# Products of a zeroed tile in three gaps of TensorE in the head of an attention and mixture-of-experts kernel

## The diff under test

A tile `idle` of 128 x 256 float32 is set to zero by DVE ahead of its first statistics. TensorE waits for that once, and at the start of steps -6, -4 and -2 it multiplies the tile by itself, 5, 5 and 12 times, into the bank `bank_st[0]`, which nothing reads before step 0 writes it. These products wait for nothing else. What was in those steps follows them.

```diff
+        idle = sb("idle", [P, T])
...
+        KEEP = {-6: 5, -4: 5, -2: 12}
...
+            nc.vector.memset(idle[:], 0.0).then_inc(s_idle, 1)
             for n in range(2):
                 stats(n, n + 1)
                 scales(n)
...
             pe.wait_ge(s_wd, 32)
 
+            pe.wait_ge(s_idle, 1)
...
             def step(at):
                 even = at.r % 2 == 0
+                for _ in range(KEEP.get(at.r, 0)):
+                    nc.tensor.matmul(bank_st[0][:, 0:T], idle[:, 0:P], idle[:], start=True, stop=True)
                 if at.r == -3:
```

More of the change, by code:

```diff
@@ L298, in xattn_moe @@
         s_beff = sem("s_beff")
+        s_idle = sem("s_idle")
         s_wx = sem("s_wx")
```

## The program it belongs to

```python
# x: (64, 64, 256), ctx: (64, 64, 256); 8 heads of 8 channels
def xattn(x, c, Wq, bq, Wk, bk, Wv, bv, Wo, bo):
    q = rotary(split_heads(Wq @ x + bq)); k = rotary(split_heads(Wk @ c + bk)); v = split_heads(Wv @ c + bv)
    p = softmax(q @ k.T / sqrt(8))
    return Wo @ merge(p @ v) + bo
x = x + xattn(layernorm(x), ctx_2048, ...)
x = x + moe_ffn(layernorm(x), ...)        # 16 experts, top 2, and a shared expert
```

## Baseline

| | before |
|---|---|
| median of 3 runs | 742.0 us (741.65 to 743.3) |
| the profiled execution's own time | 743.83 us |
| its span | 741.0 us |
| PE busy | 703.9 us (95%) |
| DVE busy | 602.5 us (81%) |
| ACT busy | 467.3 us (63%) |
| share of the chain that ended last: PE | 80% |
| the same: DVE | 11% |
| mean granted clock of TensorE | 0.995 |

### Its profile

How to read it: one execution, slowest core, us unless ns; L and a number is a source line. 1 busy time by engine, 2 the same in 40 slices (tenths; PEclk the granted TensorE clock), 3 DMA queues, 4 the chain that set the end, 5 groups by cost and what they waited for, 6 DMA issues and landing times.

```text
span 741.0 us, 19366 instructions
## 1 busy us (share of the span) xinstructions
PE 703.9 (95%) x6067; PEld 509.9 (69%) x6067; DVE 602.5 (81%) x1594; ACT 467.3 (63%) x1086; POOL 422.4 (57%) x752
## 2 busy tenths in 40 slices
PE   4699999999999999999999999999989999999995
PEld 2466666666667666676666666766668878888884
DVE  7689999899899899989989998998847535466666
ACT  4167677777777777777767777777762255555540
POOL 3454566555667667656666766673356036565652
PEclk9999999999999999999999999999999999999997
DMA  5666544455564665555555555455166435678774
GB/s 170 180 170 180 164 115 117 128 139 140 152 169 133 175 174 143 148 142 136 138 147 142 138 154 139 127 140 152 57 200 216 131 105 169 215 248 282 249 241 145
DMA packets 98545, 118.75 MB, mean 160 GB/s; under 512 B 14348, under 2 KB 82703, under 8 KB 98448
## 3 DMA queue, kind: packets, MB, share of 16 engines
q1 hardware_dynamic: 91148, 100.13, 48.7%
q0 software_dynamic: 6864, 16.93, 6.5%
q10 hardware_dynamic: 436, 0.46, 0.2%
HBM read 76.80 MB, written 42.11 MB: 160 GB/s over the span
## 4 chain that ended last, share of the span: by engine, by line
PE 80%; DVE 11%; issue 4%; POOL 3%; DMA 2%; ACT 0%; DVEq 0%; ACTq 0%; POOLq 0%
PE bank_s L1363 14%; PE bank_o L1337 14%; PE bank_st L1395 12%; PE bank_st L1515 9%; PE bank_b L1380 5%; PE bank_s L1533 5%; DVE M L1122 4%; PE bank_st L1315 4%; PE bank_b L1402 2%; PE bank_b L1409 2%; PE bank_a L1450 2%; PE bank_s L1322 2%; PE bank_b L1441 2%; PE bank_a L1418 1%; PE bank_a L1430 1%
## 5 line engine op out<-in xcount | busy, mean ns | idle before, releaser
L1122 DVE TENSOR_REDUCE M<-bank_s 128x2 f32<-128x512 f32 x512 | 339.7, 681 | 39.7 <-PE bank_s L1363 37.2
L796 ACT ACTIVATE Pr<-bank_st 128x512 f32<-128x512 f32 x503 | 292.7, 598 | 117.5 <-PE bank_st L1395 104.1
L1363 PE MATMUL bank_s<-QK 72*128 72x256 bf16 x1024 | 200.8, 279 | 10.4 <-DMA QK<-parts 5.9
L1395 PE MATMUL bank_st<-QK 98*128 98x256 bf16 x1006 | 194.0, 274 | 0.8 <-ACT Pr L796 0.2
L1363 PEld LDWEIGHTS bank_s<-QK 72*128 72x128 bf16 x1024 | 91.6, 99 | 68.6 <-DVE M L1122 40.2
L1337 PE MATMUL bank_o<-Pr,wide 128*32 128x256 f32 x2048 | 137.8, 384 | 0.5 <-ACT Pr L796 0.5
L725 POOL TENSOR_TENSOR work<-work 128x256 f32<-128x256 f32 x62 | 45.3, 730 | 156.3 <-DVE work L1157 156.3
L751 POOL DMA_INDIRECT results<-Pr,ids_out x79 | 78.8, 997 | 78.5 <-issue 42.7
L1395 PEld LDWEIGHTS bank_st<-QK 98*128 98x128 bf16 x1006 | 91.1, 98 | 33.4 <-ACT Pr L796 7.6
L1515 PE MATMUL bank_st<-QK,xn 128*128 x316 | 81.9, 382 | 0.5 <-issue 0.4
L1337 PEld LDWEIGHTS bank_o<-Pr,wide 128*32 128x32 f32 x2048 | 55.7, 109 | 34.9 <-issue 13.5
(11 more groups left out here) (170 smaller groups left out, 1083.5 us busy)
## 6 DMA issues: line engine op xcount, KB each, us to landing
QK<-parts SPq DMA_DIRECT2D x127, 288.0 KB
parts<-parts_sb SPq DMA_DIRECT2D x127, 96.0 KB, 2.3
wide<-slots SPq DMA_DIRECT2D x79, 130.0 KB, 2.5
ctx_kv<-ctx_dram SPq DMA_DIRECT2D x64, 128.0 KB, 2.4
xT_all<-results SPq DMA_DIRECT2D x14, 512.0 KB, 4.8
QK<-w_gu SPq DMA_DIRECT2D x8, 512.0 KB, 9.1
parts<-parts_sb SPq DMA_DIRECT2D x63, 64.0 KB, 2.1
X<-x_dram SPq DMA_DIRECT2D x7, 512.0 KB, 5.4
```

Of the source, the lines that this page charges most:

```text
L796: nc.scalar.activation(Pr[k][:], bank_of_scores(at.r, k)[:], ACT.Exp, scale=SCALE).then_inc(s_exp, 1)
L1122: nc.vector.tensor_reduce(M[:, c, 2 * ORDER[k]:2 * ORDER[k] + 2], bank_s[S_BANK[c][k]][:].rearrange("p (a s) -> p a s", a=2), AX.X, ALU.ma ...
L1363: last = nc.tensor.matmul(bank_s[S_BANK[at.mod(2)][k]][:, T * t:T * t + T], Q[c][0:KR, ORDER[k], P * t:P * t + P], K[c][0:KR, ORDER[k], :] ...
L1395: last = nc.tensor.matmul(bank_of_scores(at.r, k)[:, T * s:T * s + T], K[c][0:MROW + 2, ORDER[k], P * s:P * s + P], Q[c][0:MROW + 2, ORDER ...
```

## On the chip

The kernel needs nearly the same time, 0.42% more.

The kernel with the change takes 745.28 us (median of 13 runs, 743.76 to 747.19) where the kernel before took 742.0 us in the same rounds (13 runs, 740.81 to 744.13). The ratio is 1.0042, with a 95% interval of 1.0029 to 1.0056: slower by about 3 us. The profiled execution of the change took 747.12 us, with a span of 745.3 us, so it is one of the longer ones; the one before took 743.83 us, span 741.0 us, and is a long one too. The differences between these two traces are therefore those of single executions.

The account below looks back on a forecast made before the run. The head waits for the first query and key parts; from the first scores PE and DVE are both nearly full. Plus 3 us of delay minus 2 us of gain, about 1 us more: 743.0 us, between 739.6 and 746.2.

Parts of the forecast that it names:

- slower and no change: Whole kernel: slower by over 0.2%, chance 0.37; within 0.2%, chance 0.36; faster by over 0.2%, chance 0.27.
- The delay: Head: five products behind the weights' landing make DVE's first rotary and the first scores 2.5 to 3.4 us later.
- The later products cost nothing if the clock has risen: Head: the later five and twelve fill PE's waits at no cost; twelve take 5.1 us at the high level.
- The prediction's other rival: Head: clock stays low, twelve products take 10.2 us, kernel at 746 us or above; no separate chance given.
- The gain of 2 us: First scores to 50 us: fast products take PE off the critical path; DVE's 3.6 us idle caps the gain, 2 taken.
- The strongest way to the other side: Clock rises inside the first five and stays up; delay 2.5 us, 5 us back, 739.5 us; no separate chance given.
- The reading that the head's products run at the lower level: Head: TensorE at 1.2 GHz despite granted 1.00; four projection records take 2.0 us there, about 1.05 us later.

Follow-up runs that it names:

- three pairings: Kernels with against without the first five products: the change against the later products alone 0.36%, the five alone 0.38%, with sixteen products behind score pairs 0.39%.
- The kernel with the clock held: The change plus one product behind each of the 16 score pairs of steps -2 and -1: 743.09 us against 742.47 us before, ratio 1.0014.

## Review

### Why the prediction was right in its direction and short in its sum

The main cause of the outcome: the five products ahead of the first projection hold it up. TensorE is in order, and its first instruction waits for the weights, which land near 5.3 us; the products run behind that wait, for 4.6 us in the profiled execution, at 1.2 GHz, while the normalized rows lie ready. DVE's first rotary comes at 11.20 us instead of 7.94, and the store and read of QK follow it. With these five products alone the kernel took 745.5 us against 742.47 us; with the other seventeen alone 742.61 us.

The prediction gave 743.0 us (739.6 to 746.2), from 3 us of delay and 2 us of gain, with slower and no change nearly as likely. Measured were 745.28 us.

- **The delay: right in place, and in size on the median.** It was forecast as 2.5 to 3.4 us at the first rotary; the trace shows 3.26 us, and left out and put in, in three pairings, the five products cost 2.7 to 2.9 us of the kernel's time. It isn't the same in every execution: with the clock held by more products behind the scores, one in which the clock rose inside the first five has the rotary at 9.95 us, only 2.01 us late. A delay of the head is carried to the end: from the first values to the end of the span it takes 696.0 to 697.2 us in all seven traces.
- **The later products cost nothing if the clock has risen: right, as far as can be told, and the condition failed in the profiled execution.** The clock had fallen again before them, so the 24 records of the twelve took 7.31 us instead of the 5.34 us of an execution in which it was up, and they ended at 27.2 us. With the first five alone the first scores stood at 25.81 us, with all 22 at 27.16 us; of these 1.35 us, 0.93 are left at the first values (47.25 and 48.18 us). In the medians the whole of it is small: 1.0038 without the later products, 1.0042 with them, intervals that overlap. The prediction's other rival, 746 us or above with a clock that stays low, is met by some executions of the change (up to 747.19 us), though the clock in the traced one rose and fell again.
- **The gain of 2 us: the step that failed.** The prediction let PE leave the critical path from the first scores to 50 us because its products would be fast, up to the 3.6 us that DVE sits idle from 30 to 50 us. It took for granted that a clock once raised stays up. It was up from 24.0 to 34.2 us only, where DVE was nearly full already before (6.84 of 7.00 us from 24 to 31 us), so that fast products only made PE wait: it worked 4.48 of 7.00 us. Then the clock fell, and from 34.2 to 47.9 us, where DVE did have idle time to give, the products ran at 1.2 GHz as they had before. The stretch from the first scores to the first values got shorter by 0.35 us of 21.37. With sixteen more products that fill PE's waits for DVE there, the clock stayed at 1.00, the stretch took 18.84 us (in an execution of 741.17 us), and the kernel took 743.09 us in the median; so the gain was there to be had, about as large as assumed, and the change doesn't get it.
- **The strongest way to the other side, 739.5 us with a clock that stays up and a delay of 2.5 us:** shown to be two separate things. The clock that stays up gives 2.1 to 2.3 us, not 5, and in the median doesn't outweigh the first five (743.09 against 742.47 us). Only without those, and with the clock held, is the median lower: 740.32 us against 741.89 us.

The reading that the head's products run at the lower level, though the rows of the kernel before grant 1.00 there, was right. The Trainium skill, "TensorE: Matmul & The Clock Gate", Part 1, says of TensorE's start: "the default state is throttled, and activity releases the throttle". The traces agree: two records of a float32 product take about 0.85 us at the start, where the row grants 1.00, and half of that later; the kernel before shows no change of the grant near 44 us, where its products get fast.

The change's own time depends on the execution. Its 13 runs fall in two groups by the mean clock granted over the whole of each: seven runs with 0.985 to 0.991 took 743.76 to 745.28 us (median 744.0), six with 0.981 took 745.59 to 747.19 us (median 746.65). The one with a profile (0.981) is of the second kind, so the 11.20 and 27.16 us above are those of its bad case. The kernel with the clock held has the same instructions on TensorE up to the first scores, and in its trace the clock rose earlier and didn't fall before the twelve: rotary at 9.95 us and first scores at 24.43, 2.73 us earlier. That about this is what parts the two groups is an inference; no trace of the change shows its shorter kind.

What else stays open. The time of an execution outside its span is 1.8 to 1.9 us in every run of every kernel with the zeroed tile, and 2.5 to 3.1 us in most runs of the kernel before. Why isn't known, and no run has the tile without any products. So a saving of about 0.9 us that isn't the clock's stands in every comparison with the kernel before (by spans the later products alone make the kernel 1.1 us longer, medians of 740.7 and 739.6 us, where by times they cost nothing). It drops out where two kernels with the tile are compared, as in two of the three pairings for the first five and in both for the held clock. Why the clock fell before the twelve in one execution and not in another isn't shown either.

### What to carry to other kernels

Products that only keep TensorE busy are instructions of an in-order engine: they belong where it waits with nothing ready behind the wait, so ahead of the wait for the first data (that alone took the loss from 0.42 to 0.14%), and not between landed data and the first work. A raised clock pays only in a stretch that TensorE bounds; read beside it how full the next engine is, and whether the faster TensorE will then wait so much that the clock falls before that stretch comes. And judge the clock by the length of equal instructions, since the rows here grant 1.00 in the head before the clock had ever risen.

### What the runs showed of the hardware

- The clock's changes fall differently in executions of the same instructions. Up to the first scores, the change and the kernel with the clock held have the same instructions on TensorE. In one execution the first ten records took 4.63 us, all at the low pace, and the clock rose in the projection behind them; in the other they took 4.00 us, so that about three of them (0.63 us less, at about 0.21 us each) ran at the high pace. Behind the next five products TensorE waited 1.11 and 1.76 us in the one and 1.10 and 1.76 us in the other; the clock fell in the first (granted 0.50 from 17.4 us) and stayed up in the second (24 records in 5.34 us). The same section of the Trainium skill says that what watches the activity runs freely and isn't reset by the start of a kernel, so that the point of the rise varies. These two traces agree that it varies, but by more than the half microsecond either way that the section gives: by the lengths of the records, the rise came about 3 us behind the start of the first product in the one with 4.00 us and about 5 us in the other.
- Granted clock 1.00 in the rows of the kernel before, from 24 to 31 us and up to 44 us, stands beside products that take twice as long as later ones. The row can't be read as "full speed" there.
